# Graph network kernel: partial sums read as 128 tiles on the partitions, pads written four records at a time, directions computed in the edge steps

## The diff under test

- The sums are stored as tiles by 128 nodes by fields, so that a row of the reading DMA is one tile. A chunk is 32 groups (128 tiles on the partitions) instead of 128 groups, the first of them 8 groups; 25 chunks are added in a pass and one after it, with one matmul per slice instead of four. The hook can run twice in a body where the ring has 16 slots (the last pass).
- A pad DMA writes blocks of four records, 32 partitions per bucket, so there are 25 instead of 100, all in the second block. Record 0 of the pad tile names a node by its partition, records 1 to 3 still name node 0.
- The directions are no longer computed in the first block but per step of 25 columns, in the second one.
- The first chunk of the table of positions uses four PSUM banks and compares two buckets ahead.

```diff
+def chunk_ends(groups):
+    per = P // GU
+    return list(range(groups % per or per, groups + 1, per))
...
-        bodies, chunk = -(-groups // self.size), P // self.size
-        starts = [chunk * (c + 1) + -(-8 // self.size) for c in range(groups // P)] if hook else []
+        bodies = -(-groups // self.size)
+        each = max(1, self.size // 8)
+        runs = slices // each
+        starts = [-(-end // self.size) + max(1, 8 // self.size) for end in chunk_ends(groups)[:-1]] if hook else []
...
-                if c is not None and slot == slot_of_hook:
-                    hook(c, b - starts[c])
+                if c is not None and slot % (self.size // each) == slot_of_hook:
+                    hook(c, each * (b - starts[c]) + slot // (self.size // each))
...
-    sum0_d = nc.dram_tensor("sums0", (G, P, GU * F0), F32, kind="Internal").ap()
+    sum0_d = nc.dram_tensor("sums0", (G, GU, P, F0), F32, kind="Internal").ap()
...
+                    nc.gpsimd.iota(pad[:, 0, SMALL + C_DST:SMALL + C_DST + 1], pattern=[[0, 1]], base=0,
+                                   channel_multiplier=N // P, allow_small_or_imprecise_dtypes=True).then_inc(fill_ready, 1)
...
-                    for b in range(pads_early):
-                        write_pads(b)
...
-                    between = [directions_a, lambda: directions_b(1), lambda: directions_b(2), directions_c,
...
-                               lambda: directions_e(2), table_a, table_b]
+                    between = [lambda: None, table_a, table_b]
...
-                        nc.scalar.activation(small[:, :, C_RHAT:C_RHAT + 3], rhat[:, cols, :], ACT.Copy)
...
+                            if k == 1:
+                                act.wait_ge(norm_asked, st + 1)
+                                nc.scalar.activation(root[:, :], norm[:, :], ACT.Sqrt).then_inc(norm_ready, 1)
...
-                    for b in range(pads_early, B):
-                        write_pads(b)
-                    pool.wait_ge(pads_out, 16 * B)
+                    pool.wait_ge(fill_out, 16)
+                    for d in range(B // PADS):
+                        write_pads(d)
+                    pool.wait_ge(pads_out, 16 * (B // PADS))
...
-                    with pe.Fori(0, B // 2) as i:
-                        for s in range(2):
-                            position(0, 2 * i + s, s)
+                    with pe.Fori(0, B // 4) as i:
+                        for s in range(4):
+                            position(0, 4 * i + s, s, BANKS[s])
...
+                            compare(0, b + 2, (s + 2) % 4)
...
+                        v = rhat[:, bass.ds(st * STEP, STEP), :]
+                        nc.vector.tensor_tensor(squares[:, :, :], v, v, ALU.mult).then_inc(dir_link, 1)
+                        dve.wait_ge(dir_link, 4 * st + 1)
+                        nc.vector.tensor_reduce(norm[:, :], squares[:, :, :], AX.X, ALU.add).then_inc(norm_asked, 1)
...
+                        nc.vector.tensor_scalar(norm[:, :], root[:, :], 1e-12, None, ALU.add).then_inc(dir_link, 1)
+                        dve.wait_ge(dir_link, 4 * st + 2)
+                        nc.vector.reciprocal(norm[:, :], norm[:, :]).then_inc(dir_link, 1)
...
-            for u in range(GU):
-                last = nc.tensor.matmul(ps_of(sh, bank, lc * F), sh.owner[:, c * GU + u, :], part[:, :, u, :],
-                                        start=(u == 0), stop=(u == GU - 1))
-            last.then_inc(part_used, 1)
+            nc.tensor.matmul(ps_of(sh, bank, run), sh.owner[0:rows(c), c, :], part[0:rows(c), :], start=True,
+                             stop=True).then_inc(part_used, 1)
...
-                for u in range(GU):
-                    last = nc.tensor.matmul(ps_of(sh, s, lc * F), sh.owner[0:R, done * GU + u, :], part[:, s, :, u, :],
-                                            start=(u == 0), stop=(u == GU - 1))
-                last.then_inc(last_summed, 1)
+                nc.tensor.matmul(ps_of(sh, s, run), sh.owner[:, last, :], part[:, s, :], start=True, stop=True)\
+                  .then_inc(last_summed, 1)
...
-                    sp.dma_start(sum_d[bass.ds(index(n, -3), 1)].rearrange("o p x -> p (o x)"),
-                                 sums[:, slot].rearrange("p u f -> p (u f)")).then_inc(sums_out[slot], 16)
+                    sp.dma_start(sum_d[bass.ds(index(n, -3), 1)].rearrange("o u p f -> p (o u) f"), sums[:, slot])\
+                      .then_inc(sums_out[slot], 16)
```

More of the change, by code:

```diff
@@ L86, in walk @@
             loop(done, a)
-            loop(a, a + slices, c)
-            done = a + slices
+            loop(a, a + runs, c)
+            done = a + runs
         loop(done, bodies)
         for b in range(bodies - 2, bodies + 2):
-            body(b, next((c for c, a in enumerate(starts) if a <= b < a + slices), None))
+            body(b, next((c for c, a in enumerate(starts) if a <= b < a + runs), None))
 RING4 = Ring(RING)
@@ L110, in gnn @@
     G = -(-units // (GU * RING)) * RING
-    K = P
-    CH = -(-G // K)
+    first_chunk = chunk_ends(G)[0]
+    K, CH = P, len(chunk_ends(G))
     STEP, BATCH = 25, 5
@@ L118, in gnn @@
     chunks += [C - even] if C > even else []
-    LAST = G * GU * UNIT * P - E - B * UNIT * P + P
+    PADS = 4
+    LAST = G * GU * UNIT * P - E - B * UNIT * P + P + (PADS - 1) * P
     assert LAST >= P and B <= P
@@ L199, in gnn, with write_pads @@
             pads_out = sems("pads_out", True)
-            pads_early = B // 5
-            pad = sbs("pad", [P, UNIT, REC], F32)
-            pad_to = sbs("pad_to", [P, B], U32)
+            pad = sbs("pad", [P, PADS, REC], F32)
+            pad_to = sbs("pad_to", [P, B // PADS], U32)
             span = sbs("span", [K, 2 * P], F32)
-            unit_no = sbs("unit_no", [K, CH * GU], F32)
-            def write_pads(b):
+            unit_no = sbs("unit_no", [K, CH], F32)
+            def write_pads(d):
                 nc.gpsimd.indirect_dma_start(
-                    out=rec_d.rearrange("g u p (j f) -> (g u p j) f", f=UNIT * REC),
-                    out_offset=bass.IndirectOffsetOnAxis(ap=pad_to[:, b:b + 1], axis=0),
+                    out=rec_d.rearrange("g u (q j) f -> (g u q) (j f)", j=PADS),
+                    out_offset=bass.IndirectOffsetOnAxis(ap=pad_to[:, d:d + 1], axis=0),
                     in_=pad[:, :, :].rearrange("p j f -> p (j f)"), in_offset=None).then_inc(pads_out, 16)
@@ L264, in _ @@
                     pool.wait_ge(fill_ready, 1)
-                    nc.gpsimd.memset(pad[:, :, SMALL + C_NLO:SMALL + C_NLO + 1], 1.0).then_inc(fill_ready, 1)
+                    nc.gpsimd.memset(pad[:, :, SMALL + C_NLO:SMALL + C_NLO + 1], 1.0)
+                    nc.gpsimd.iota(pad[:, 0, SMALL + C_DST:SMALL + C_DST + 1], pattern=[[0, 1]], base=0,
+                                   channel_multiplier=N // P, allow_small_or_imprecise_dtypes=True).then_inc(fill_ready, 1)
                     nc.gpsimd.iota(iota_n[:, :], pattern=[[-1, P]], base=0, channel_multiplier=0,
@@ L382, in _ @@
                     nc.vector.tensor_copy(ident_b[:, :], ident[:, :])
+                    for k in range(1, PADS):
+                        of = order[k * P // PADS:(k + 1) * P // PADS, :]
+                        nc.vector.tensor_scalar(of, of, float(-k * P // PADS), None, ALU.add)
                     dve.wait_ge(rows_bc, 1)
@@ L394, in table_b @@
                     def table_b():
[L395 removed]
+                        dve.wait_ge(rt_ready, 1)
                         ln_behind(link, h_sb, lnv)
                         dve.engine_nop().then_inc(h_ready, 1)
[L399 to L423, removed]
[L425 to L428 removed]
+                    between = [lambda: None, table_a, table_b]
                     for s in range(4):
@@ L460, in _ @@
                     dve.wait_ge(starts_ready, 1)
-                    link(nc.vector.tensor_scalar(nb[:, 4:5], nb[:, 0:1], 1.0 / UNIT, None, ALU.mult))
+                    link(nc.vector.tensor_scalar(nb[:, 4:5], nb[:, 0:1], 1.0 / PADS, None, ALU.mult))
                     floor_of(nb[:, 0:1], nb[:, 4:5], nbi[:, :], nb[:, 2:3])
-                    link(nc.vector.scalar_tensor_tensor(out=ends[:, 1:2], in0=nb[:, 3:4], scalar=float(P),
+                    link(nc.vector.scalar_tensor_tensor(out=ends[:, 1:2], in0=nb[:, 3:4], scalar=float(P // PADS),
                                                         in1=nb[:, 0:1], op0=ALU.mult, op1=ALU.subtract))
-                    link(nc.vector.scalar_tensor_tensor(out=ends[:, 0:1], in0=ps[0:B, 7, 64:65], scalar=float(P),
+                    link(nc.vector.scalar_tensor_tensor(out=ends[:, 0:1], in0=ps[0:B, 7, 64:65], scalar=float(P // PADS),
                                                         in1=nb[:, 0:1], op0=ALU.mult, op1=ALU.add))
@@ L477, in _ @@
                     link(nc.vector.tensor_copy(ends_bc[:, :, :], ps[:, 6, 0:3 * P].rearrange("p (k b) -> p k b", b=P)[:, :, 0:B]))
```

(92 more changed lines are left out.)

49 lines of the change are left out of this document (24 added, 25 removed).

## The program it belongs to

```python
h = relu(layernorm(x))
rhat = edge_vec / (norm(edge_vec, axis=-1, keepdims=True) + 1e-12)
w = relu(edge_attr @ w1 + b1) @ w2 + b2            # 48 -> 320 per edge, once per convolution
msg = einsum(h[dst], w, rhat * sqrt(3))            # 16 scalars (and 4 vectors in the first)
out = segment_sum(msg, src, N) / max(count, 1)     # then normalised over the nodes
# message layer:
m = silu(einsum('ei,ej,ijh->eh', h2[col], edge_attr_8, W_msg)) @ W_lin
agg = segment_sum(m, row, N)
x = x + silu(einsum('ni,nh,ihk->nk', h2, agg, W_upd)) @ W_out
```

## Where the time went without the edit

| what | value |
|---|---|
| median of three runs | 16543.97 us (16530.06 to 16545.62) |
| the profiled execution's own time, its span | 16551.47 us, 16549.7 us |
| busy share of the span: PE, DVE, ACT, POOL | 84%, 61%, 50%, 72% |
| granted TensorE clock, mean | 0.685 |
| hardware queue q1: packets, MB, share of 16 engines | 1521980, 637.15, 16.0% |
| software queue q0: packets, MB, share of 16 engines | 445680, 504.93, 15.0% |
| reads of the sums in the passes (L812) | 96 DMAs of 928 or 1024 KB |

### Profiler output for the unedited kernel

One profiled execution on the slowest core, in us unless ns is written; L12 is line 12 of the kernel. 1 busy time (PEld: TensorE's weight loads), 2 busy tenths in 40 slices (PEclk: granted clock), 3 DMA queues, 4 the chain that ended last, 5 costly groups with the idle time before them and its releaser, 6 DMA issues. The chain is left out here.

```text
span 16549.7 us, 308256 instructions
## 1 busy us (share of the span) xinstructions
PE 13920.5 (84%) x82370; PEld 10561.8 (64%) x82370; DVE 10012.7 (61%) x19803; ACT 8244.2 (50%) x25009; POOL 11880.7 (72%) x12351
## 2 busy tenths in 40 slices
PE   5777777775599988988879999999998888989887
PEld 3545555555466666666656666666665778888884
DVE  7554444443466666666656666666665566666664
ACT  0222222222266666666646666666665566666662
POOL 3677777777677777777757777777775677777772
PEclk7555555555567677777766767767666788888886
DMA  1222222222233333333342333323334222222222
GB/s 44 80 82 86 86 86 86 86 86 86 69 58 77 58 77 74 62 77 71 65 69 52 63 53 63 63 53 63 60 56 53 71 71 73 73 76 73 71 73 40
DMA packets 1967872, 1144.72 MB, mean 69 GB/s; under 512 B 1669338, under 2 KB 1841860, under 8 KB 1960840
## 3 DMA queue, kind: packets, MB, share of 16 engines
q1 hardware_dynamic: 1521980, 637.15, 16.0%
q0 software_dynamic: 445680, 504.93, 15.0%
HBM read 748.30 MB, written 392.54 MB: 69 GB/s over the span
## 5 line engine op out<-in xcount | busy, mean ns | idle before, releaser
L1047 POOL DMA_INDIRECT xs_c<-table,at_c x6464 | 6136.3, 949 | 2134.9 <-issue 1871.5
L1124 PE MATMUL ps<-w_part_c,hid_c 97*128 97x320 bf16 x19392 | 4301.5, 393 | 577.4 <-DVE prod_c L1172 563.8
L646 POOL DMA_INDIRECT rec_sorted<-rec,to x3125 | 3032.4, 970 | 1045.4 <-issue 942.9
L1124 PEld LDWEIGHTS ps<-w_part_c,hid_c 97*128 97x128 bf16 x19392 | 2337.1, 126 | 1987.6 <-DVE prod_c L1172 644.4
L1172 DVE TENSOR_TENSOR prod_c<-ps,xs_c 128x640 f32<-128x640 f32 x3232 | 2528.7, 819 | 1622.2 <-DMA xs_c<-table,at_c 1166.1
L1471 POOL DMA_INDIRECT ys<-table,at x2626 | 2570.1, 979 | 804.4 <-issue 762.3
L1136 PEld LDWEIGHTS ps<-msg_c,owns_c 128*128 128x128 f32 x12928 | 2205.3, 252 | 453.1 <-DVE msg_c L1187 220.8
L1180 DVE TENSOR_REDUCE msg_c<-prod_c 128x40 f32<-128x640 f32 (+1 forms) x3232 | 2479.5, 809 | 0.0
L1136 PE MATMUL ps<-msg_c,owns_c 128*128 128x29 f32 (+1 forms) x12928 | 2135.6, 307 | 191.6 <-DVE msg_c L1187 124.7
L699 PE MATMUL ps<-w1s,attr_t 49*128 49x96 f32 x6250 | 1512.2, 425 | 883.2 <-ACT attr_t L618 879.5
L699 PEld LDWEIGHTS ps<-w1s,attr_t 49*128 49x128 f32 x6250 | 1363.5, 323 | 1283.2 <-ACT attr_t L618 1153.3
(11 more groups left out here) (266 smaller groups left out, 14738.6 us busy)
## 6 DMA issues: line engine op xcount, KB each, us to landing
recs_c<-rec_sorted SPq DMA_DIRECT2D x1616, 170.0 KB
xs_c<-table,at_c POOLq DMA_INDIRECT x6464
in<-in_ea SPq DMA_DIRECT2D x125, 600.0 KB
rec_sorted<-rec,to POOLq DMA_INDIRECT x3125
part<-sums SPq DMA_DIRECT2D x48, 1024.0 KB
sums<-sums_c SPq DMA_DIRECT2D x808, 58.0 KB
part<-sums SPq DMA_DIRECT2D x48, 928.0 KB
ys<-table,at POOLq DMA_INDIRECT x2626
```

The costliest lines, as they stand in the source:

```text
L646: nc.gpsimd.indirect_dma_start(out=rec_rows, out_offset=bass.IndirectOffsetOnAxis(ap=to[:, s, k:k + 1], axis=0), in_=rec[:, s, k, :], in_o ...
L1047: nc.gpsimd.indirect_dma_start(out=xs[:, slot, t, :], out_offset=None, in_=tab_d, in_offset=bass.IndirectOffsetOnAxis(ap=at[:, slot, t:t + ...
L1124: last = nc.tensor.matmul(ps[:, 2 + t, 0:320], hid[:, n[1] % 2, t, part // 2, :], w_part[:, part, :], start=(part == 0), stop=(part == 2))
```

## On the chip

The kernel now needs 1.2% less time.

The changed kernel takes 16340.74 us (median of four runs, 16335.46 to 16348.02); beside it the kernel before took 16544.46 us. The ratio is 0.9879, interval 0.9862 to 0.9896: 200 us faster, 172 to 228 us.

The account below looks back on a forecast made before the run. GpSimd's indirect DMAs were taken to pace three long stretches. Gains of 45 + 65 + 79 + 40 + 10 us less 33 us of costs made 206 us, so 16338 us was predicted, range 16270 to 16430.

Parts of the forecast that it names:

- What paces the passes: Three long stretches: GpSimd's indirect DMAs set the pace, one gather per 1.253 us; gains lie before scatters and at pass ends.
- Counting: Before the scatters: PE waits 61.1 us for DVE's comparisons; moving direction arithmetic into the edge steps gives back about 45 us.
- The table of positions: Before the scatters: with four banks and comparison two ahead, PE sets the round; 100 rounds give back about 65 us.
- Against it, direction operations: Edge steps: direction operations in the chain at chunk boundaries cost 12 us.
- Tail sums: Behind each pass: one matmul per slice instead of four saves 37 us, then about 21 us in each of two passes: 79 us.
- Pass ends: Ends of three passes, where all pads name node 0: other nodes for one record in four relieve DMA by 40 us.
- shorter bursts: Sum matmuls: their shorter bursts may give 10 us.
- More packets: Writes of the sums: quadrupled sum packets cost about 15 us.
- the way to slower: Sums leave in 384 more packets per group, 0.67 us each group; if all showed in 2424 groups, about 17960 us.
- two more drain bodies: Two more drain bodies cost 6 us, counted against the change.

## Afterwards

### Why the prediction was right in its sum, and where its terms missed

The main cause of the 200 us is the new layout of the partial sums: with it put back alone, 116 us came back. By the traces 90 us of them lie in the three tails, from the first read of the sums that are left behind a pass to the start of the next pass or the end. In the first tail 32 matmuls in 49.81 us became 8 in 8.12 us; the other two have half as many each. Both the smaller number and a higher granted clock made that: with four matmuls for each one again the tails took 41 us more on 128 partitions and 88 us more on 40. Next come the pads, which now name other nodes than node 0: 40 us by the time of the run that undid this, known to about 40 us either way, and 54 us by the ends of the three passes in its trace. Then come the earlier end of the first block without the 20 early pads (20 us by the run that left them out of the kernel before), and about 20 us from the table of positions, which only the traces show.

The forecast of 16338 us was met within 3 us, but by luck: it was a sum in which errors of both signs cancelled. Ahead of the first pass 98 us net were forecast and 39 us came; for the tails 79 us and 90 us; for the passes 40 + 10 - 6 - 15 = 29 us and 74 us.

- **What paces the passes.** The forecast said that GpSimd's gathers do, and that the change can win only before the scatters and at the ends of the passes. It held: 2394 gathers in 3000 us of pass 2 before and after.
- **Counting, 45 us.** PE waited 61.1 us for DVE's comparisons while the edges were counted, and with the direction arithmetic gone from that block 45 us of it were to come back. Too high. The address table of the pads was ready at 257.93 us before and at 223.35 us after, 34.6 us earlier. PE did not lose all of its wait for the comparisons, 32.5 of 61.1 us are left.
- **The table of positions, 65 us.** This step failed. The first 100 rounds, one per bucket, were to be paced by PE with four banks. The forecast took ScalarE's wait of 195.0 us for them and summed three matmul durations to 1.19 us for a round. The timeline shows those matmuls starting 0.16 to 0.21 us apart, overlapped, and the old loop at 0.97 us a round. From its first comparison to ScalarE's first operation behind it, the loop took 99.2 us before and 79.6 us after, so 19.7 us. It is DVE that sets the round of 0.78 us now, with a comparison of 0.29 us and a copy of 0.43 us, while PE's weight loads stand idle for 0.44 us a round (changed kernel, timeline):

```profile
297.07 0.29 DVE L704 TENSOR_SCALAR eq<-bucket,iota_p 128x250 bf16<-128x250 bf16 x1
...
297.29 0.44 DVE L743 COPY_PREDICATED pos<-eq,ps 128x250 f32<-128x250 uint16 x1
297.47 0.10 PEld L655 LDWEIGHTS ps<-eq,tri_b 128*128 128x128 bf16 x1 [0.44 <-issue]
...
297.87 0.29 DVE L704 TENSOR_SCALAR eq<-bucket,iota_p 128x250 bf16<-128x250 bf16 x1
```

- **The early pads, not counted.** The forecast put nothing on the 20 pad DMAs in the first block. In the trace before, DVE ended the first block's work at 278.4 us, but the block waited for GpSimd, which wrote 20 pads until 298.2 us. This was worth 22 us by the trace and 20 us by the run without them. The first five of those DMAs took 3.3 to 4.3 us each instead of 0.96 us, all while DVE ran its 3125-wide operations (kernel before, timeline):

```profile
269.71 3.42 DVE L493 TENSOR_TENSOR f<-f 100x3125 f32<-100x3125 f32 x1
270.81 4.26 POOL L207 DMA_INDIRECT rec_sorted<-pad,pad_to  x1 [0.30 <-issue]
...
279.53 0.96 POOL L207 DMA_INDIRECT rec_sorted<-pad,pad_to  x1 [0.30 <-issue]
```

  The Trainium skill, GPSIMD Engine Reference, section "Key points", says that GpSimd shares its interfaces to SBUF with VectorE and contends with some of VectorE's instructions. These rows agree with it; no run separated it from other causes.
- **Against it, direction operations 12 us.** This was the price of computing the directions inside the edge steps. Three times too low. The first scatter came 74.1 us earlier (359.1 instead of 433.2 us), but the first gather only 39.3 us. The five small DVE operations and the square root lengthen the chain of each step; while DVE also fills the table for the steps ahead, some of the first steps took 33.7 us, and GpSimd waited 2.4 us in each. Its timeline in the changed kernel:

```profile
426.26 0.96 POOL L639 DMA_INDIRECT rec_sorted<-rec,to  x1 [3.87 <-DVE rec L787]
459.99 0.95 POOL L639 DMA_INDIRECT rec_sorted<-rec,to  x1 [2.41 <-DVE rec L787]
493.72 0.96 POOL L639 DMA_INDIRECT rec_sorted<-rec,to  x1 [2.41 <-DVE rec L787]
```

  With the directions back in the first block the stretch from the first scatter to the first gather was 39 us shorter (4062.1 instead of 4101.1 us), the first scatter came 35 us later, and the time was the same (ratio 0.9876 against 0.9879). So the 45 us less 12 us of this move were in truth nothing. Before the passes, then, 98 us net were forecast and 39 us came.
- **Tail sums, 79 us.** One matmul per slice instead of four was to leave a quarter of the matmul time behind each pass. The tails won 90 us by the traces. The step named the number of matmuls alone, and that is half of it. Four matmuls on 128 partitions in place of one cost only 36 us (41 us by its trace); four on 40 partitions cost 83 us (88 us by its trace), at a granted clock of 0.50 throughout, where that with 128 partitions rose to 1.00.
- **Pass ends, 40 us, and shorter bursts, 10 us.** The pads' other nodes were to relieve the DMA engines at the end of each pass, and the shorter bursts of sum matmuls to help in the pass. The row of 20 gathers in 40 us that the forecast read has its last gather about 9 us before its end, so it shows the slowing too large; the full 40 us before it have 26 gathers. Still the term was too small. The passes won 74 us in the traces (6.6 + 28.0 + 39.2). With all pads on node 0 again passes 1 and 2 gave back 7 and 25 us, nearly all that they had won, so shorter bursts gave nothing there. At the end of pass 3 both showed: from the last gather to the last read of tail sums it took 56.2 us before, 24.0 us after, 45.4 us with the pads on node 0, and 35.5 us with the old sums. So by the traces the pads are worth 7.1 + 25.1 + 21.4 = 54 us, and the layout 12 us at the end of pass 3.
- **More packets, 15 us, and the way to slower, about 17960 us.** The sums now leave in four times as many packets. That costs nothing that a run shows: pass 2 takes 4050.7 us with the pieces of 116 and 64 bytes and 4051.8 us with the old rows. The DMA share rose from 0.32 to 0.36 in pass 2, and from 0.37 to 0.48 in pass 1 (5000 to 8000 us), which took 4066.9 us against 4063.5 us with the old rows; neither is full. The middle of pass 3 varied between the profiled runs by about one per cent (772 to 782 gathers in 1000 us), with either layout, so nothing is read from it. The 6 us against the change for two more drain bodies (the loop bodies in which a pass runs out) are shown by no run.

At the end of a pass the change to the pads goes further than one record in four. By the kernel's code a plain DMA fills the last 11 tiles from record 0 of the pad tile, so there all 128 records name nodes of their own.

What was not tried: the four banks alone, so their 20 us stand on the two traces; and whether all four records of a pad block with nodes of their own would win more. The DMA share of 1.05 between 12600 and 12640 us of pass 2 leaves that open, as GpSimd issued its full 33 gathers there.

### What to carry to other kernels

Where one engine paces the long loops, look at the seams: the sums that are left behind a loop, its run-out, and the engine that a block's end waits for. Put the many small rows on all 128 partitions before reducing them by a matmul: here that cut the number of matmuls to a quarter, and on all partitions they were granted a higher clock than on 40. When work is moved out of a serial block into a loop, add what it lengthens in that loop's chain to what it saves, and take the price of overlapped instructions from the distance of their starts, not from their durations.

### What the runs showed of the hardware that was not expected

- A row of fp32 matmuls that kept PE busy for 49.81 us on 40 partitions was granted 0.50 (1.2 GHz) throughout; the same row on 128 partitions was granted 1.00 (2.4 GHz) in a later part of it and took 27.8 us. The Trainium skill, TensorE: Matmul & The Clock Gate, section "Part 1: The HAM clock gate", says that the array's clock has two states, 1.2 and 2.4 GHz. The stretches read here, at 0.50 and at 1.00, agree with it. Between the two runs nothing was changed but the number of partitions in the operands, and PE was busy without a gap in both.
- Where the indirect DMAs at the end of a pass read one row with all of their 128 descriptors, the DMA share was 0.92 to 0.97 and GpSimd had waits of up to 6.2 us before some of them (26 in a full 40 us instead of 33). With rows of their own for one record in four, and for all in the last 11 tiles, it issued all 33, at a DMA share of 1.05. So it is not the share that tells the slow stretch from the fast one.
- Four times as many packets in the writes of the sums, with the same bytes, changed the time of passes 1 and 2 by no more than 4 us, at DMA shares of 0.48 and 0.36. For pass 3, at 0.35, the variation between runs hides anything under about 40 us.
